# Another order of work in the cross layer of a two-block attention kernel

## What was changed

On TensorE, quad 1's key features are computed between the second and third scores of quad 0, ahead of pair 15's product with the values, and pair 15's denominators follow that product at once. In each quad `weigh_q(c - 2)` stands between the first and second scores, and key features and the first transposes behind the second; quad 4 is no exception any more. The four projected pieces of the first batch all stand in quad 5. The layer norm transposes stand earlier in quad 3 and later in quad 7. In the tail `gated` 0, 1 and 2 each stand one step earlier. VectorE, ScalarE and GpSimd follow; on VectorE the reciprocals of a tile stand ahead of more of the other work, and the first tile's reciprocal of a quad ahead of the next quad's key features. No operation is added, dropped or changed in shape. The hunks are, in order: TensorE (two), GpSimd, ScalarE (two), VectorE (two).

```diff
@@ -1065,6 +1065,7 @@
                         open_three()
                         scores_q(0, 0)
                         scores_q(0, 1)
+                        key_features(1)
                         scores_q(0, 2)
                     if g == 3:
                         hidden(1, 0)
@@ -1079,66 +1080,62 @@
                             hidden(1, 1)
                     if g == 14:
                         key_features(0)
+                    if g == 15:
+                        denominators(15)
 
             def cross_attention():
 
                 scores_q(0, 3)
-                denominators(NPAIR - 1)
                 weight_products(1)
-                key_features(1)
                 for c in range(1, QUADS):
-                    if c == 4:
-                        turn_q(c - 1, 0, 1)
-                        key_features(c + 1)
                     scores_q(c, 0)
-                    scores_q(c, 1)
                     if c >= 2:
                         weigh_q(c - 2)
-                    if c == 7:
-                        turn3(3, 0)
-                    if c != 4:
-                        turn_q(c - 1, 0, 1)
-                        if c + 1 < QUADS:
-                            key_features(c + 1)
+                    scores_q(c, 1)
+                    if c + 1 < QUADS:
+                        key_features(c + 1)
+                    if c == 5:
+                        piece_out(2, 0, 0)
+                    turn_q(c - 1, 0, 1)
                     if c == 1:
                         spread_inverse(1, 0)
                     if c == 2:
                         piece_out(1, 1, 0)
-                    if c == 6:
-                        piece_out(2, 0, 2)
+                    if c == 3:
+                        turn3(2, 1)
+                    if c == 5:
+                        piece_out(2, 0, 1)
+                    if c == 7:
+                        turn3(3, 0)
                     scores_q(c, 2)
                     turn_q(c - 1, 2)
                     if c == 1:
                         spread_inverse(1, 1)
+                        spread_inverse(1, 2)
                     if c == 2:
                         piece_out(1, 1, 1)
-                    if c == 3:
-                        turn3(2, 1)
                     if c == 5:
-                        piece_out(2, 0, 0)
-                    if c == 6:
-                        piece_out(2, 0, 3)
+                        piece_out(2, 0, 2)
                     scores_q(c, 3)
                     turn_q(c - 1, 3, 4)
                     if c == 1:
-                        spread_inverse(1, 2)
                         spread_inverse(1, 3)
                     if c == 2:
                         piece_out(1, 1, 2)
                         piece_out(1, 1, 3)
                     if c == 5:
-                        piece_out(2, 0, 1)
+                        piece_out(2, 0, 3)
 
             self_attention()
             cross_attention()
+            gated(0)
             weigh_q(QUADS - 2)
             turn_q(QUADS - 1, 0, 1)
-            gated(0)
+            gated(1)
             turn_q(QUADS - 1, 2, 3, 4)
-            gated(1)
+            gated(2)
             weigh_q(QUADS - 1)
             loaded("wf")
-            gated(2)
             gated(3)
             out_last(0)
             out_last(1)
@@ -1377,16 +1374,15 @@
             for c in range(QUADS):
                 if c == 3:
                     normal(2, 1, X)
+                if c == 6:
+                    normal(3, 0, X)
                 for qt in range(TB):
                     scale_q(c, qt)
-                    if c == 6 and qt == 1:
-                        normal(3, 0, X)
                     if c == 4 and qt == 1:
                         pool.wait_ge(xc_done[2], 2)
                         add_bias(2, "bo2", 1)
-                    if c == 7 and qt == 1:
-                        pool.wait_ge(xc_done[3], 1)
-                        add_bias(3, "bf", 0)
+            pool.wait_ge(xc_done[3], 1)
+            add_bias(3, "bf", 0)
             for half in range(2):
                 pool.wait_ge(xc_done[3], half + 2)
                 add_bias(3, "bf", 1, half)
@@ -1632,31 +1628,29 @@
             def cross_attention():
 
                 exponentials_q(0, 0)
+                key_features(1)
                 exponentials_q(0, 1)
                 exponentials_q(0, 2)
                 weighted(NPAIR - 1)
+                inverse_guess(1)
                 exponentials_q(0, 3)
-                inverse_guess(1)
                 weight_products(1)
-                key_features(1)
                 for c in range(1, QUADS):
                     if c == 3:
                         root(2, 1)
-                    if c == 4:
-                        key_features(c + 1)
+                    if c == 6:
+                        root(3, 0)
                     exponentials_q(c, 0)
-                    exponentials_q(c, 1)
                     if c >= 2:
                         weighted_q(c - 2)
-                    if c != 4 and c + 1 < QUADS:
+                    exponentials_q(c, 1)
+                    if c + 1 < QUADS:
                         key_features(c + 1)
+                    if c == 3:
+                        scale_features(2, 1)
                     if c == 7:
                         scale_features(3, 0)
                     exponentials_q(c, 2)
-                    if c == 6:
-                        root(3, 0)
-                    if c == 3:
-                        scale_features(2, 1)
                     exponentials_q(c, 3)
                     if c == 4:
                         leading_weights("wp", Wk, wp)
@@ -1723,9 +1717,9 @@
             scale_features(1, 0)
             self_attention()
             cross_attention()
-            weighted_q(QUADS - 2)
             act.preload_act_table_set("gelu_and_others")
             gate(0)
+            weighted_q(QUADS - 2)
             gate(1)
             weighted_q(QUADS - 1)
             gate(2)
@@ -2065,58 +2059,55 @@
 
                 maxima_q(0, 0)
                 maxima_q(0, 1)
+                key_features(1)
+                inverse_q(0, 0)
                 maxima_q(0, 2)
-                inverse_q(0, 0)
                 inverse_q(0, 1)
+                inverse_q(0, 2)
                 maxima_q(0, 3)
-                inverse_q(0, 2)
                 inverse(1)
                 inverse_split(1)
-                key_features(1)
                 for c in range(1, QUADS):
-                    if c == 4:
-                        inverse_q(c - 1, 3)
-                        key_features(c + 1)
+                    inverse_q(c - 1, 3)
                     maxima_q(c, 0)
                     maxima_q(c, 1)
-                    if c != 4:
-                        inverse_q(c - 1, 3)
+                    inverse_q(c, 0)
+                    if c + 1 < QUADS:
+                        key_features(c + 1)
+                    if c == 5:
+                        residual_piece(2, 0, 0)
                     read_turn(c - 1, 0, 1)
-                    inverse_q(c, 0)
-                    if c != 4 and c + 1 < QUADS:
-                        key_features(c + 1)
+                    inverse_q(c, 1)
                     if c == 1:
                         normalise(1, 0)
                     if c == 2:
                         residual_piece(1, 1, 0)
-                    if c == 6:
-                        residual_piece(2, 0, 2)
+                    if c == 5:
+                        residual_piece(2, 0, 1)
                     maxima_q(c, 2)
-                    inverse_q(c, 1)
                     read_turn(c - 1, 2)
                     if c == 1:
                         normalise(1, 1)
+                        normalise(1, 2)
                     if c == 2:
                         residual_piece(1, 1, 1)
                     if c == 5:
-                        residual_piece(2, 0, 0)
-                    if c == 6:
-                        residual_piece(2, 0, 3)
-                    if c == 7:
-                        trailing_features(3, 0)
+                        residual_piece(2, 0, 2)
+                    inverse_q(c, 2)
                     maxima_q(c, 3)
                     if c == 3:
                         trailing_features(2, 1)
+                    if c == 7:
+                        trailing_features(3, 0)
                     read_turn(c - 1, 3, 4)
-                    inverse_q(c, 2)
                     if c == 1:
-                        normalise(1, 2)
                         normalise(1, 3)
                     if c == 2:
                         residual_piece(1, 1, 2)
                         residual_piece(1, 1, 3)
                     if c == 5:
-                        residual_piece(2, 0, 1)
+                        residual_piece(2, 0, 3)
+                    if c == 6:
                         trailing_weights("wp", Wk, wp)
 
             def glu(n):
@@ -2156,8 +2147,9 @@
             self_attention()
```

(3 more changed lines are left out.)

## The program it belongs to

```python
def _attn(xq, xc, Wq, Wk, Wv, Wo, bo):          # 16 heads of 64
    q, k, v = heads(xq @ Wq), heads(xc @ Wk), heads(xc @ Wv)
    scores = jnp.einsum('bnhd,bshd->bhns', q, k) * scale
    attn = jax.nn.softmax(scores, axis=-1)
    out = jnp.einsum('bhns,bshd->bnhd', attn, v)
    return out.reshape(B, N, HEADS * D_HEAD) @ Wo + bo

x = _attn(_ln(x, g1, b1), _ln(x, g1, b1), Wq1, Wk1, Wv1, Wo1, bo1) + x
x = _attn(_ln(x, g2, b2), context, Wq2, Wk2, Wv2, Wo2, bo2) + x
x = _geglu_ff(_ln(x, g3, b3), Wp, bp, Wf, bf) + x
```

## Where the time went without the edit

| what | us |
|---|---|
| median of 3 runs (lowest to highest) | 441.77 (440.38 to 442.28) |
| the profiled execution's own time | 442.98 |
| its span in the trace | 441.2 |
| TensorE busy (PE) | 419.9 (95%) |
| VectorE busy (DVE) | 270.1 (61%) |
| ScalarE busy (ACT) | 244.7 (55%) |
| GpSimd busy (POOL) | 228.0 (52%) |

### One profiled run, no edit

The page is one execution under the profiler, slowest core; times in us unless marked ns, Lnnn a source line. Parts: engine busy times, 40 slices in busy tenths (PEclk is TensorE's granted clock), DMA queues, the critical chain, the costliest instruction groups (busy, mean ns, idle before and its releaser), DMA issues.

```text
span 441.2 us, 7032 instructions
## 1 busy us (share of the span) xinstructions
PE 419.9 (95%) x2652; PEld 274.6 (62%) x2652; DVE 270.1 (61%) x502; ACT 244.7 (55%) x515; POOL 228.0 (52%) x245
## 2 busy tenths in 40 slices
PE   8999999999999999999999999996989799998997
PEld 5644664566555656555556665563869577774697
DVE  2766736586884587467666738523676666665454
ACT  3854555565558267465556406576453867575443
POOL 5687101047884799345665538674332746467010
PEclk9999999999999999999999999999799999998999
DMA  7700000000000100000001010002001000000001
GB/s 238 244 0 3 1 1 0 1 0 1 1 0 1 37 1 0 1 0 1 1 1 48 1 36 2 1 0 71 1 1 28 23 0 3 1 0 1 1 1 48
DMA packets 8144, 8.88 MB, mean 20 GB/s; under 512 B 560, under 2 KB 6384, under 8 KB 8112
## 3 DMA queue, kind: packets, MB, share of 16 engines
q1 hardware_dynamic: 8112, 8.45, 6.1%
HBM read 7.92 MB, written 0.52 MB: 19 GB/s over the span
## 4 chain that ended last, share of the span: by engine, by line
PE 83%; DVE 10%; ACT 4%; issue 2%; DVEq 0%
PE PV L802 12%; PE ST L773 10%; PE ST L392 6%; PE M L750 5%; PE ST L775 3%; PE ST L894 3%; PE ST L848 2%; PE ST L922 2%; PE ST L726 2%; ACT PT L1568 2%; PE ST L728 2%; PE ST L950 2%; PE M L835 2%; PE DEN L910 2%; PE DEN L816 2%
## 5 line engine op out<-in xcount | busy, mean ns | idle before, releaser
L1932 DVE TENSOR_REDUCE maxw<-M 128x1 f32<-128x512 f32 x128 | 83.7, 687 | 32.9 <-PE M L750 32.5
L1524 ACT ACTIVATE PT<-ST 128x1024 f32<-128x1024 f32 x64 | 65.6, 1026 | 24.1 <-PE ST L775 24.1
L1354 POOL TENSOR_TENSOR psums<-psums,PT 128x1024 f32<-128x1024 f32 x32 | 76.4, 2389 | 2.5
L1350 POOL TENSOR_TENSOR psums<-PT 128x1024 f32<-128x1024 f32 x16 | 38.2, 2390 | 75.9 <-ACT PT L1524 75.7
L773 PE MATMUL ST<-R 64*128 64x512 f32 x384 | 74.2, 413 | 0.7 <-DVE R L1967 0.5
L802 PE MATMUL PV<-PT,V 128*64 128x512 f32 x256 | 58.7, 599 | 0.0
L1373 POOL TENSOR_TENSOR PT<-PT,maxw 128x512 f32<-128x512 f32 x32 | 33.7, 1055 | 47.7 <-DVE maxw L1980 42.5
L750 PE MATMUL M<-R 64*128 64x512 f32 x128 | 54.6, 438 | 0.1
L773 PEld LDWEIGHTS ST<-R 64*128 64x128 f32 x384 | 42.2, 184 | 13.7 <-ACT PT L1524 8.8
L1568 ACT ACTIVATE PT<-ST,maxw 128x154 f32<-128x154 f32 x92 | 34.5, 398 | 24.9 <-DVE maxw L1973 24.9
L802 PEld LDWEIGHTS PV<-PT,V 128*64 128x64 f32 x256 | 16.9, 136 | 35.3 <-issue 35.1
(11 more groups left out here) (304 smaller groups left out, 886.3 us busy)
## 6 DMA issues: line engine op xcount, KB each, us to landing
Wo<-in_wo SPq DMA_DIRECT2D x2, 512.0 KB, 6.7
xnT<-in_xT SPq DMA_DIRECT2D x2, 256.0 KB, 3.5
psums<-in_sel SPq DMA_DIRECT2D x1, 512.0 KB, 5.0
X<-in_x SPq DMA_DIRECT2D x1, 512.0 KB, 7.6
w<-in_w SPq DMA_DIRECT2D x2, 256.0 KB, 8.0
PT<-in_wq SPq DMA_DIRECT2D x1, 512.0 KB, 8.4
PT<-in_wk SPq DMA_DIRECT2D x1, 512.0 KB, 8.7
PT<-in_wv SPq DMA_DIRECT2D x1, 512.0 KB, 9.2
```

The source lines that it names most:

```text
L1350: ins = pool.tensor_tensor(u, p[:, 0], p[:, 1], ALU.add)
L1354: ins = pool.tensor_tensor(u, u, p[:, c], ALU.add)
L1524: act.activation(PT1[:, g % 2, c], bank(("st", g, c))[:, :, :], ACT.Exp, scale=HD ** -0.5).then_inc(att.exp, 1)
L1932: dve.tensor_reduce(maxw[:, g % 2, 0, at:at + 1], take()[:, :], AX, ALU.max, negate=True).then_inc(m_free, 1)
```

## Forecast, written ahead of the run

The prediction took the cross layer as bound by TensorE, except where in-order waits on other engines leave it idle. It summed 441.8 - 3 (start) - 2 (tail) = 436.8 us, between 433.5 and 440.5.

## Measured

Change in run time: +2.2%.

The change makes the kernel slower: 451.12 us (median of 4 runs, 450.77 to 451.68) against 441.52 us for the kernel before beside it. The ratio is 1.0221, with a 95% interval of 1.0195 to 1.0246. The profiled execution has a span of 449.4 us against 441.2 us, so 8.2 us are to be found in the traces.

A forecast was written before the change was run, and what follows sets the result against it.

The forecast's parts named there:

- The start of the layer: Quad 1's first scores come after 3.78 us idle; computing them during the reciprocals gains only about 3 us.
- The 0.61: Share of the clock granted in the five microseconds after quad 1's first scores start, before the change.
- the middle, quads 3 to 7: Quad 3's transposes wait longer, later waits shrink as much, and moved projected pieces shift work only: nothing gained.
- the layer norm's transpose: Quad 3: the wait for GpSimd grows from 1.13 to about 2.4 us, later waits shrink by as much.
- Moving the pieces to quad 5: Projected pieces placed in quad 5: shifts work only, no gain or loss.
- The tail: Second last weighing: gated product fills its 1.87 us wait and saves most of the slow 1.6 us; gain about 2 us.
- The new wait for the last bank: End of the layer: a new wait of about 1 us takes back some of the gain there.
- The strongest way to end slower: Earlier quad 3 transposes and VectorE reciprocals ahead of key features stall TensorE, lowering its clock: 444 us; slower 0.08.

## Afterwards

### Why the prediction was wrong

The prediction was 436.8 us, faster; the measured time is 451.12 us, slower than the kernel before by 9.6 us (ratio 1.0221). The main cause is the order inside quads 1 to 7 of the cross layer, and in it the early reciprocals on VectorE. With the whole order inside the quads undone and everything else of the change kept, the kernel took 437.6 us, 13.5 us less. With the early reciprocals alone added to that kernel it took 446.01 us (8.4 us more), with key features ahead of the transposes alone 441.56 us (4.0 us more), with the weighing between the scores alone 438.56 us (1.0 us more).

These differences compare medians from different chips. By the ratios to the kernel before on the same chip the whole order costs 3.4%, and the three parts 1.9%, 1.1% and 0.4%. Of the 8.4 us of the reciprocals some 2 go with a slower clock: the runs of that kernel with a mean granted clock of 0.996 took 444.0 us, those with 0.988 about 446.1 us.

The mechanism is a hand-over, not work: VectorE, which runs its instructions in order, is made to wait for ScalarE in two kinds of places.

The first is the early reciprocal. It takes 0.18 us but needs ScalarE's last exponential of its tile. In the new order it stands ahead of the next tile's maxima, and these are what ScalarE's next exponentials need. So VectorE waits for ScalarE (1.06 us in quad 4), then ScalarE for VectorE (0.93 us), and the two run in turn instead of side by side. With this order alone added to the kernel of 437.6 us, VectorE's waits for exponentials grew from 0.5 to 10.5 us. TensorE's waits for what VectorE does behind grew with them: ahead of the weighings of quads 5 and 7 from 0.18 and 0.19 to 1.28 and 1.30 us, and for the low part of the two layer norms from 0.96 to 2.44 us and from 0.96 to 2.53 us. That GpSimd's scaling needs the reciprocals early did not help: in the kernel after it waited longer for them in all (50.0 us for 42.5 us).

The second is the next quad's key features, which now stand ahead of the copies of the first two transposes. In quad 4 VectorE waits 2.15 us for ScalarE's copy of them, and TensorE's third transpose then waits 1.76 us for the transposed copies, and again 1.76 us in quad 6. With only this order undone in the kernel after, these waits were gone; with only the early reciprocals undone, they stayed at 1.76 us. In the kernel before, TensorE did not wait there, and it waited 0.18 and 0.89 us ahead of the weighings of quads 5 and 7, where the kernel after waits 1.62 and 1.61 us.

Step by step; in the traces, of the 8.2 us lost in all, 1.8 us are gained up to quad 2, 7.8 us are lost from there to the last transpose of quad 7, and 2.2 us in the tail:

- The start of the layer was to gain about 3 us, since quad 1's scores need no longer wait for its key features behind the self attention's reciprocals. The mechanism was right and the size too small: with the start alone changed, the kernel before took 437.27 us, 5.7 us less than its own runs on that chip (442.93 us). Of the 5.6 us in the trace, 3.9 us are there when the projection in quad 2 starts (325.07 against 329.00). Waits make up 2.3 us of these (those over 0.3 us are 3.5 us in all instead of 5.8 us), and the rest goes with the clock, which was granted at 1.00 from 310 to 320 us instead of 0.80. (The 0.61 that the prediction gave to the five microseconds behind the wait is that of 310 to 315 us; from 305 to 310 us it was 0.71.) The other 1.6 us are the slow clock in the tail, which the prediction had put down to the tail's own wait. Inside the whole change the lead at the projection in quad 2 was only 1.8 us (327.24 against 329.00). There it is the key features ahead of the transposes that take it: with that order alone undone the projection starts at 325.31, with the early reciprocals alone undone at 327.36.
- In the middle, quads 3 to 7, nothing was to be gained or lost. This is the step that failed. Of quads 4 to 7 it said only that moving the projected pieces shifts work, and it gave the order inside the quads no term. From the projection in quad 2 to the last transpose of quad 7 TensorE took 78.1 us (327.24 to 405.31) instead of 70.3 us (329.00 to 399.28). In quad 3, where it looked, the details were wrong as well: the layer norm's transpose was to wait about 2.4 us and the later waits to shrink by as much. It waited 0.94 us instead of 1.13 us, and the later wait, at the start of quad 4, grew from 1.81 to 2.54 us, so the two are 3.48 us in place of 2.94 us.
- Moving the pieces to quad 5 was to shift work only. This held: with them there, but the old order inside the quads, TensorE waits no more than 0.40 us in quad 6 and 0.19 us at the weighing behind it.
- The tail was to gain about 2 us, the gated product filling the wait ahead of the second last weighing. This step failed too. From the last transpose of quad 7 to the output projection TensorE took 20.6 us (405.31 to 425.94) instead of 18.5 us (399.28 to 417.74). The gated product itself waits 2.75 us for the layer norm's low part, which on VectorE now stands behind one more maxima and a waiting reciprocal; with the old order inside the quads this wait is 0.96 us. The new wait for the last bank was rightly seen at about 1 us (1.02 us). Nor does the new tail gain anything where nothing is late before it: with the changed start, pieces and tail and the old order inside the quads that stretch takes 17.3 us, with the changed start alone 16.8 us, both at a granted clock of 1.00 from 400 to 410 us, and the two kernels take 437.6 and 437.27 us on one chip.
- The strongest way to end slower was named as the earlier transposes in quad 3 together with VectorE's reciprocals ahead of the key features. That has the largest of the three causes in it, but it was given 444 us and a chance of 0.08 for all that is slower. It looked for harm through TensorE's clock. In quads 4 and 6 the clock stays at 1.00, and the harm there is idle time.

What the profile of before could have told: from 360 to 370 us TensorE is 9.74 us busy and ScalarE 9.08 us. This is the end of quad 4 and the start of quad 5, where no projected piece stands. There is almost no slack on either engine, so a hand-over of about 1 us for a tile has nowhere to hide.

### What to carry to other kernels

On an engine that runs in order, a short instruction holds up all behind it until its latest input is there. Before moving one forward, look at when its producer ends, and at what behind it was ready sooner, above all if that producer itself waits for the instruction behind. Price the order in the stage that has the least filler work, not as an average over stages. And when one edit in a bundle removes a wait of 3.8 us, run it alone: here it was worth 5.7 us, and its companions took back more than that.

### What the runs showed of the hardware

The same idle time does not always bring the slow clock. Before the second last weighing TensorE waits 1.87 us in the kernel before and with the start alone changed. In the first the weighing takes 2.88 us (granted clock 0.83 from 400 to 410 us), in the second 1.94 us (1.00 in the same window). In the kernel after, a wait of 2.54 us at 352.21 is followed by scores at their full speed (0.52 us for the first stretch), while with the early reciprocals alone 2.44 us at the same place are followed by 0.78 us. The wait of 2.75 us at 408.71 is followed by a gated product whose first stretch takes 1.05 us, where it takes 0.70 us with the old order inside the quads. Of the Trainium skill, the page TensorE: Matmul & The Clock Gate says in its section "What's actually happening" that "the default state is throttled, and activity releases the throttle"; the traces agree that slow stretches begin behind idle time, but which idle time brings one was not settled here. It moves results: 1.6 us of the gain of the changed start lie in a stage that it does not touch.
